# Graph attention on one core: first loads on two queues, zeros ahead of the first product, a two-column opening of the count banks, and GpSimd waiting for matmuls itself

## What was changed

The first two weight matrices come as a quarter and three quarters, one on SyncE's queue and the other on ScalarE's; the sources of the edges are loaded later. Fourteen matmuls of zeros stand ahead of the first product. The transposes of the edge numbers move from behind its second chunk to behind its first. `prepare_biases` is cut in two, and the picks go behind the first round; the preparation of sources and keys goes behind the split of the fourth weight. Four A products instead of two precede the first round. The first eight window numbers are written before the reduction. Each round's bank is opened with 2 columns instead of 314. In the second block GpSimd waits for the matmuls' own semaphore, and TensorE's waits and signals for it go.

```diff
--- before.py
+++ after.py
@@ -44,7 +44,9 @@
 BLK_SHIFT = 17
 BLK_MUL = (1 << BLK_SHIFT) // SB + 1
 assert all((n * BLK_MUL) >> BLK_SHIFT == n // SB for n in range(N)) and N * BLK_MUL < 1 << 24
-CONSTS = 9
+CONSTS = 8
+
+WARM = 14
 SCALE = float(D) ** -0.5
 BIG = 1e30
 COUNT_SCALE = 4.0
@@ -92,9 +94,9 @@
     for h in range(H):
         if h:
             items += [(("M", h, m), 12) for m in range(KT)]
-        items += [(("uw", h, 0), 16)] + ([(("dots", 0, 0), 1)] if h == 0 else [])
-        items += [(("A", h, 0), 12), (("turn", h, 0), 2)]
-        items += [(("A", h, m), 12) for m in range(1, KT)] + [(("vs", h, 0), 8), (("B", h, 0), 12)]
+        items += [(("uw", h, 0), 16)] + [(("A", h, m), 12) for m in range(KT)]
+        items += [(("vs", h, 0), 8), (("turn", h, 0), 2)] + ([(("dots", 0, 0), 1)] if h == 1 else [])
+        items += [(("B", h, 0), 12)]
         if h == H - 1:
             items += [(("rows", 0, 0), 4), (("rows", 1, 0), 4)]
         items += [(("B", h, m), 12) for m in range(1, KT)]
@@ -102,7 +104,7 @@
 
 
 
-HEAD_START, TAIL = 42, 12
+HEAD_START, TAIL = 62, 12
 ITEMS = sequence()
 TOTAL = sum(n for _, n in ITEMS)
 
@@ -207,15 +209,15 @@
         dst_in, src_in, bias_in, row_in = sem("dst_in"), sem("src_in"), sem("bias_in"), sem("row_in")
         x_in = [sem(f"x_in{k}") for k in range(len(X_PARTS) + 1)]
         raw_in = [sem(f"raw_in{j}") for j in range(RAWS)]
-        first_in = [[sem(f"first_in{j}{c}") for c in range(KT)] for j in range(2)]
-        pad_done, consts, tiny_done = sem("pad_done"), sem("consts"), sem("tiny_done")
+        first_in = [[sem(f"first_in{j}{c}") for c in range(2)] for j in range(2)]
+        pad_done, consts, tiny_done, zero_done = sem("pad_done"), sem("consts"), sem("tiny_done"), sem("zero_done")
         step_d, dw_done, gt_done, vals_done, rng_done = (sem("dve_step"), sem("dw_done"), sem("gt_done"),
                                                          sem("vals_done"), sem("rng_done"))
         stats_done, var_done, std_done, norm_done = sem("stats_done"), sem("var_done"), sem("std_done"), sem("norm_done")
         h_done, gt_read = sem("h_done"), sem("gt_read")
         first_hi, first_lo, w_hi_done, w_lo_done, eye_added = (sem("first_hi"), sem("first_lo"), sem("w_hi_done"),
                                                                sem("w_lo_done"), sem("eye_added"))
-        bias_ready = sem("bias_ready")
+        bias_ready, picks_ready = sem("bias_ready"), sem("picks_ready")
         m0_done, m0_taken = sem("m0_done"), sem("m0_taken")
         prod_done, prod_free, b_part, b_hi, b_lo = (sem("prod_done"), sem("prod_free"), sem("b_part"), sem("b_hi"),
                                                     sem("b_lo"))
@@ -258,17 +260,15 @@
                 rows = dram["L"][r * KW * WIN:(r + 1) * KW * WIN, :].rearrange("(k d) (a c) -> (d a) k c", k=KW, a=BLK)
                 sp.dma_start(rows, logs[r % LOG_SLOTS][:, :, :]).then_inc(logs_stored[r % LOG_SLOTS], 16)
 
-            for c in range(KT):
-                for n in range(2):
-                    m, h = LOADS[n]
-                    sp.dma_start(raw[n][:, c, :], io[NAMES[m]][h][:, c, :]).then_inc(first_in[n][c], 16)
-                if c == 0:
-                    sp.dma_start(dst_i[:, :], io["dst"]).then_inc(dst_in, 16)
-                    sp.dma_start(src_i[:, :], io["src"]).then_inc(src_in, 16)
+            m, h = LOADS[0]
+            sp.dma_start(raw[0][:, 0, :], io[NAMES[m]][h][:, 0, :]).then_inc(first_in[0][0], 16)
+            sp.dma_start(dst_i[:, :], io["dst"]).then_inc(dst_in, 16)
+            sp.dma_start(raw[0][:, 1:KT, :], io[NAMES[m]][h][:, 1:KT, :]).then_inc(first_in[0][1], 16)
             load(2)
             for n, name in enumerate(("bq", "bk", "bv", "bs")):
                 sp.dma_start(bias[:, n, :], io[name]).then_inc(bias_in, 16)
             load(3)
+            sp.dma_start(src_i[:, :], io["src"]).then_inc(src_in, 16)
             load(4)
             sp.wait_ge(pad_done, 3)
             sp.dma_start(vs_rows[4:5, :], io["blin"].rearrange("(o d) -> o d", o=1)).then_inc(row_in, 16)
@@ -312,6 +312,7 @@
                 return nc.gpsimd.iota(out, pattern=pattern, base=base, channel_multiplier=step,
                                       allow_small_or_imprecise_dtypes=True)
 
+            nc.gpsimd.memset(zero16[:, :], 0.0).then_inc(zero_done, 1)
             nc.gpsimd.memset(xs[:, NT - 1, :], 0.0).then_inc(pad_done, 1)
             nc.gpsimd.memset(keep["ident"][:, :], 1.0).then_inc(pad_done, 1)
             pool.wait_ge(pad_done, 2)
@@ -325,16 +326,16 @@
             iota(up[:, :], [[CB, TB]], 1, 1).then_inc(consts, 1)
             iota(down[:, :], [[-CB, TB]], CH, -1).then_inc(consts, 1)
             iota(iota_col[:, :], [[1, SBP]]).then_inc(consts, 1)
-            nc.gpsimd.memset(zero16[:, :], 0.0).then_inc(consts, 1)
             nc.gpsimd.memset(tiny[:, :], NONE).then_inc(tiny_done, 1)
 
+            for w in range(WIN_SLOTS):
+                iota(win_iota[:, w, :], [[1, P]], w * P).then_inc(win_keys, 1)
             pool.wait_ge(vals_done, 1)
             nc.gpsimd.partition_all_reduce(rng[:, :, :].rearrange("p a w -> p (a w)"),
                                            vals[:, :, :].rearrange("p a w -> p (a w)"), CB, RMAX).then_inc(rng_done, 1)
-            for w in range(NW):
-                if w >= WIN_SLOTS:
-
-                    pool.wait_ge(win_done, (w - WIN_SLOTS) // KW + 1)
+            for w in range(WIN_SLOTS, NW):
+
+                pool.wait_ge(win_done, (w - WIN_SLOTS) // KW + 1)
                 iota(win_iota[:, w % WIN_SLOTS, :], [[1, P]], w * P).then_inc(win_keys, 1)
 
         @block.scalar
@@ -380,9 +381,12 @@
                                           bank[:, 0:2 * KT].rearrange("p (m k) -> p k m", k=2))
                 last.then_inc(prod_free, 1)
 
+            m, h = LOADS[1]
+            act.dma_start(raw[1][:, 0, :], io[NAMES[m]][h][:, 0, :]).then_inc(first_in[1][0], 16)
+            act.dma_start(raw[1][:, 1:KT, :], io[NAMES[m]][h][:, 1:KT, :]).then_inc(first_in[1][1], 16)
             for c in range(KT):
                 for n in range(2):
-                    act.wait_ge(first_in[n][c], 16)
+                    act.wait_ge(first_in[n][min(c, 1)], 16)
                     nc.scalar.copy(w_hi[n][:, c, :], raw[n][:, c, :]).then_inc(first_hi, 1)
             for n in range(2, HIS):
                 split_hi(n)
@@ -448,11 +452,15 @@
 
             def prepare_biases():
                 dve.wait_ge(bias_in, 64)
-                dve.wait_ge(consts, 4)
+                dve.wait_ge(consts, 2)
                 for n, (group, at) in enumerate(((0, 0), (1, 2), (2, 0), (2, 2))):
                     hi, lo = bias_r[:, :, group, at], bias_r[:, :, group, at + 1]
                     step(nc.vector.tensor_copy(hi, bias[:, n, :]))
-                    nc.vector.tensor_tensor(lo, bias[:, n, :], hi.bitcast(F32), ALU.subtract)
+                    last = nc.vector.tensor_tensor(lo, bias[:, n, :], hi.bitcast(F32), ALU.subtract)
+                last.then_inc(bias_ready, 1)
+
+            def prepare_picks():
+                dve.wait_ge(consts, 4)
 
                 step(nc.vector.tensor_scalar(quarter[:, :], row_number[:, :], 32.0, None, ALU.is_ge))
                 for a in (64, 96):
@@ -466,25 +474,17 @@
                     nc.vector.tensor_scalar(out[:, :], ones[:, :], pick[:, n:n + 1], None, ALU.mult)
                 step(nc.vector.tensor_tensor(bkq[:, :], bias[:, 0, :], bias[:, 1, :], ALU.mult))
                 nc.vector.tensor_reduce(bkq4[:, :], bkq[:, :].rearrange("p (h c) -> p h c", h=H), AX_X,
-                                        ALU.add).then_inc(bias_ready, 1)
+                                        ALU.add).then_inc(picks_ready, 1)
 
             first_lo_of(0)
             dve.wait_ge(dst_in, 16)
             step(nc.vector.tensor_scalar(dw_i[:, :], dst_i[:, :], WIN.bit_length() - 1, None, ALU.arith_shift_right))
             nc.vector.tensor_copy(dwf[:, :], dw_i[:, :]).then_inc(dw_done, 1)
-            first_lo_of(1)
-            nc.vector.tensor_copy(dstf[:, :], dst_i[:, :])
-            dve.wait_ge(src_in, 16)
-            step(nc.vector.tensor_copy(srcf[:, :], src_i[:, :]))
-            step(nc.vector.tensor_scalar(blk_i[:, :], srcf[:, :], float(BLK_MUL), None, ALU.mult))
-            first_lo_of(2)
-            step(nc.vector.tensor_scalar(blk_i[:, :], blk_i[:, :], BLK_SHIFT, None, ALU.arith_shift_right))
-            step(nc.vector.tensor_copy(blk[:, :], blk_i[:, :]))
-            first_lo_of(3)
+            for c in range(1, KT):
+                first_lo_of(c)
+            prepare_biases()
             add_eye()
             split_lo(2)
-            prepare_biases()
-
             dve.wait_ge(gt_done, 1)
             for b in range(TB):
                 nc.vector.tensor_reduce(ends[:, b, 0:1], gps[b], AX_X, ALU.min)
@@ -507,6 +507,12 @@
```

(33 more changed lines are left out.)

## What the kernel has to compute

```python
h = relu(layernorm(x))                       # x: 1250 x 512, float32
q, k, v = h @ Wq + bq, h @ Wk + bk, h @ Wv + bv      # 4 heads of 512
alpha = (q[dst] * k[src]).sum(-1) / sqrt(512)        # 41250 edges
attn = exp(alpha - segment_max(alpha, dst)[dst])     # softmax over the edges of a node
attn = attn / segment_sum(attn, dst)[dst]
agg = segment_sum(attn[:, :, None] * v[src], dst).reshape(1250, 2048)
x_attn = agg + h @ Wskip + bskip
y = x_attn @ Wlin + blin + x_attn[:, :512]
out = x + gamma * (y - mean(y)) / sqrt(var(y) + 1e-5) + beta
```

## Baseline

| what | before |
|---|---|
| time, median of 3 | 1104.38 us |
| the profiled execution: time, span | 1103.92 us, 1102.2 us |
| TensorE matmuls, busy | 1069.4 us (97%) |
| VectorE, ScalarE, GpSimd, busy | 520.5, 325.2, 45.2 us |
| 0 to 46 us: TensorE busy, granted clock, DMA | 28.15 us, 0.92, 248 GB/s |
| 46 to 90 us: TensorE, VectorE busy | 44.00, 35.71 us of 44.00 |
| 180 to 225 us: TensorE, VectorE busy | 45.00, 28.51 us of 45.00 |

### Its profile

How to read it: one execution, slowest core, us unless ns; L and a number is a source line. 1 busy time by engine, 2 the same in 40 slices (tenths; PEclk the granted TensorE clock), 3 DMA queues, 4 the chain that set the end, 5 groups by cost and what they waited for, 6 DMA issues and landing times. The chain is left out here.

```text
span 1102.2 us, 16387 instructions
## 1 busy us (share of the span) xinstructions
PE 1069.4 (97%) x5563; PEld 872.7 (79%) x5563; DVE 520.5 (47%) x974; ACT 325.2 (30%) x534; POOL 45.2 (4%) x119
## 2 busy tenths in 40 slices
PE   6799999989999999999999999999999999999996
PEld 4587877767888888888888888888888888888885
DVE  5687867524033444422344444134444422455667
ACT  5334354421322222242222223322222232222322
POOL 1200000000000000000000000000000000140000
PEclk9899999989999999999999999999999999999999
DMA  8395453210011111000111110101111100311121
GB/s 317 109 280 189 161 193 118 76 55 4 36 62 62 46 46 46 26 22 38 61 46 46 46 46 23 38 23 61 46 46 46 46 0 0 116 46 46 47 84 56
DMA packets 30698, 78.80 MB, mean 71 GB/s; under 512 B 3215, under 2 KB 13705, under 8 KB 27334
## 3 DMA queue, kind: packets, MB, share of 16 engines
q1 hardware_dynamic: 28966, 68.46, 19.0%
q0 software_dynamic: 1696, 9.90, 2.5%
HBM read 60.97 MB, written 17.38 MB: 71 GB/s over the span
## 5 line engine op out<-in xcount | busy, mean ns | idle before, releaser
L69 PE MATMUL sps<-hT_hi,qt_hi 128*128 128x512 f32 (+1 forms) x480 | 178.4, 372 | 0.0
L71 PE MATMUL sps<-hT_hi,qt_lo 128*128 128x512 f32 (+1 forms) x480 | 169.9, 354 | 0.0
L70 PE MATMUL sps<-hT_lo,qt_hi 128*128 128x512 f32 (+1 forms) x480 | 169.1, 352 | 0.0
L69 PE MATMUL wps<-g_hi,pt_hi 128*128 128x512 f32 (+1 forms) x400 | 157.0, 393 | 0.0
L70 PE MATMUL wps<-g_lo,pt_hi 128*128 128x512 f32 (+1 forms) x400 | 156.0, 390 | 0.0
L71 PE MATMUL wps<-g_hi,pt_lo 128*128 128x512 f32 (+1 forms) x400 | 155.9, 390 | 0.0
L1095 DVE TENSOR_TENSOR pt_lo<-tps,pt_hi 128x512 fp32r<-128x512 f32 (+1 forms) x120 | 66.5, 557 | 166.4 <-ACT pt_hi L980 89.4
L980 ACT CAST pt_hi<-tps 128x512 fp32r<-128x512 f32 (+1 forms) x120 | 57.3, 481 | 265.9 <-PE tps L836 265.9
L71 PEld LDWEIGHTS sps<-hT_hi,qt_lo 128*128 128x128 f32 x480 | 90.8, 189 | 13.5
L70 PEld LDWEIGHTS sps<-hT_lo,qt_hi 128*128 128x128 f32 x480 | 91.2, 190 | 10.8
L69 PEld LDWEIGHTS sps<-hT_hi,qt_hi 128*128 128x128 f32 x480 | 90.9, 189 | 10.5
(11 more groups left out here) (221 smaller groups left out, 1575.4 us busy)
## 6 DMA issues: line engine op xcount, KB each, us to landing
logs_in<-log_counts SPq DMA_DIRECT2D x40, 625.0 KB, 3.9
log_counts<-log_round SPq DMA_DIRECT2D x40, 157.0 KB, 3.1
raw<-in_Wv SPq DMA_DIRECT2D x4, 1024.0 KB, 5.0
raw<-in_Ws SPq DMA_DIRECT2D x4, 1024.0 KB, 6.2
M_all<-m_out SPq DMA_DIRECT2D x16, 256.0 KB, 3.2
A_all<-o_a SPq DMA_DIRECT2D x16, 256.0 KB, 3.2
a_raw<-A_all POOLq DMA_DIRECT2D x4, 1024.0 KB, 5.1
raw<-in_Wl SPq DMA_DIRECT2D x3, 1024.0 KB, 8.4
```

The lines of the kernel that those rows point to most:

```text
L69: nc.tensor.matmul(out, l_hi, r_hi, start=start, stop=False, skip_group_check=True)
L70: nc.tensor.matmul(out, l_hi, r_lo, start=False, stop=False, skip_group_check=True)
L71: return nc.tensor.matmul(out, l_lo, r_hi, start=False, stop=stop, skip_group_check=True)
```

## Measured

Run time went down by 1.5%.

The changed kernel takes 1087.82 us (median of 4 runs, 1086.74 to 1088.28) against 1104.83 us for the kernel before on the same chip: a ratio of 0.9848, 95% interval 0.9835 to 0.9861, some 17 us less.

What follows compares the result with a forecast made beforehand. TensorE, busy 97% of the span, was taken to bound the kernel. First stage 9.5, counts 3.3 and second stage 2.2 us sum to 15 us, from 1104.4 to 1089.4 us; predicted 1089.5 us, range 1085 to 1095.

Steps and rivals of the forecast that it cites:

- GpSimd's waits: Second block: GpSimd waits for the matmuls instead of TensorE waiting for its own and signalling; about 2.2 us return.
- opening of the banks: Counts: 2 columns instead of 314 open each of 40 rounds, weights still loaded; 0.08 us saved each, 3.3 us.
- first stage: Work up to the counts: fewer waits and less slow-clock time on TensorE, net of new waits, about 9.5 us.
- the bias wait: First stage: TensorE's 3.9 us idle for the bias arithmetic should go, as biases are split before the identity is added.
- The later slow stretches shrink from two to one: First stage, after the first matmuls: one slow-clock stretch on TensorE instead of two, with no size of its own.
- The zeros warm the clock, worth about 2 us: Start of the first stage: zero matmuls spare the first matmuls the slow clock (0.63 us each), about 2 us.
- The first product ends where it did: First stage: the zeros' gain is offset by waiting for larger load pieces, so the first product's end stays unchanged.
- The second chunk: First product: the larger pieces land together, so TensorE waits about 3 us for its second chunk.
- the forecast wait of 4 us: Between bias rows and first A product: new wait, as the second operand's split stands behind window arithmetic on VectorE.
- I expect no wait there: First one-hots: early window numbers and four A products ahead of the counts remove the wait, 5.8 us before.
- The strongest doubt: 768 KB pieces land some 5 us later, delay VectorE's chain and make VectorE the limit; near 1105 us; within 0.2%: 0.03.

## Afterwards

### Why the prediction was right

The main cause of the 17 us is the new order of the work ahead of the counts: with it alone the kernel took 1095.68 us against 1104.21, 8.5 us, about half. TensorE bounds this kernel (97% busy), so what returns is its idle time, and with it the slow clock that came behind the idle time. With the order alone it no longer waits 3.9 us for the biases and waits 1.2 instead of 5.8 us for one-hots, while its wait ahead of the first A product grows from 1.3 to 3.7 us: 6.1 us less idle in all. It also has one stretch behind such waits with matmuls of 512 columns 0.43 instead of 0.23 us apart, where the kernel before had two; by these distances that is some 2 us more, an estimate. The one-hots come sooner because GpSimd writes the window numbers before its reduction, and TensorE needs them later because four A products stand ahead of the counts. Both are needed: with the numbers behind the reduction again the changed kernel took 1091.86 us, with two products ahead 1093.36 us, each of them 0.4 to 0.6% slower than the changed kernel. The rest is two parts that cost TensorE time of its own: GpSimd's waits in the second block, alone worth 5.0 us (1099.23 us), and the two-column opening of the banks, alone timed as 5.0 us (1099.26 us).

The traces add up more closely than the times. At the first matmuls of the second block the new order alone is 7.6 us ahead of the kernel before, the two-column opening alone 3.4 us, together 11.0; the changed kernel is 10.9 us ahead there, and gains 4.8 us behind it, where the waits are.

The prediction said 1089.5 us, and 1087.82 was measured. Its sum was good in part by luck, because misses of opposite sign cancelled: by the traces the first stage was forecast 2.0 us too high and GpSimd's waits 2.6 us too low.

- First stage, forecast as 9.5 us from the order, the loads and the zeros together. The order alone gave 8.5 us as timed and 7.6 us in the trace, and the changed kernel 7.5 us in the trace (10.9 less the 3.4 of the opening). The waits that the prediction named, 3.9 + 5.8 - 4, give 5.7 us; the rest of the 9.5 was left to the slow stretches, without a price. Right: the bias wait goes, and a new one opens ahead of the first A product, since the split of its second operand stands behind the window arithmetic on VectorE; that product starts at 28.1 to 28.2 us with either set of loads.
- "The later slow stretches shrink from two to one": with the order alone that is what the trace shows. The changed kernel has none in the first block: its granted clock is 1.00 from 0 to 46 us and from 46 to 60 us, where it was 0.92 and 0.90.
- "The zeros warm the clock, worth about 2 us": this failed. The zeros end at 5.6 us, TensorE then idles 3.0 us for the first split, and the next matmuls stand 0.43 us apart (1.2 GHz) until 13.05 us, as the first ones did before. With the same zeros and the window numbers behind the reduction the first three starts stood 0.34 and 0.23 us apart and then 0.43 from 9.13 us on, so the clock had risen to 2.4 GHz and fell after the idle time of 2.7 us. With the same zeros and two products ahead of the counts the matmuls stood 0.43 us apart until 11.06 us.
- "The first product ends where it did": this failed. With quarters and three-quarters on two queues the data of the first product came some 1.7 us later; it started at 8.3 to 8.6 us in three kernels with these loads, at 6.6 to 6.9 us in five with the old ones, and ended 2.4 us later (22.95 us instead of about 20.5). The second chunk was waited for 0.4 us and not 3. The delay cost nothing, because the A product waits for VectorE until 28.2 us anyway: the forecast wait of 4 us ahead of it measured 1.4 us, and 3.1 us with the old loads. With loads and zeros both undone the kernel took 1087.65 us, the same ratio to the kernel before as with them (0.9847 and 0.9848). So these two parts together paid nothing; neither was undone alone. The Trainium skill, "DMA: Bandwidth & Descriptors", section "Issuing engines are not separate DMA queues", says that transfers of several issuing engines share the same 16 DMA engines and that a second issuer saves only the time to start them. The trace agrees: the DMA engines were busy all the time from 4 to 8 us (share 1.0), and the first splits on ScalarE started at 6.62 and 7.15 us instead of 3.77 and 5.52 us.
- "I expect no wait there" for the one-hots: in the first round there was none, but 2.2 us were left in later rounds, in four pieces, as TensorE's first rounds are now short and VectorE must also do a weight split and the picks between them. The picks behind the first round cost another 1.0 us that was not foreseen.
- The opening of the banks was mis-sized as a term: 0.08 us each was forecast from a weight load as the floor (3.3 us, though 40 times 0.08 is 3.2), and 0.10 us was measured (0.14 us to the next start before, 0.04 after), 4.0 us for 40 rounds, of which 3.4 us were left at the end of the first block with the opening alone. The weight load is no floor here: its record takes 0.10 us, and the next matmul starts 0.04 us behind the opening. The Trainium skill, "TensorE: Matmul & The Clock Gate", section "Back-to-back issue gap", gives for a matmul by itself about 60 cycles at 2.4 GHz, 25 ns, for up to 64 columns, and N / 2.4 + 2.5 ns above. An estimate from that for this step is 133 ns down to 25 ns, 0.11 us saved, and the trace is near it. The timed gains of the three parts alone sum to 8.5 + 5.0 + 5.0 = 18.5 us, and together without the new loads they gave 16.6 us. The 1.9 us between them are what the order alone and the opening alone gained in the second block (0.7 and 1.2 us between the spans), where the granted clock was 0.93 from 220 to 243 us instead of 0.85; neither changes anything there, so that part of their times is luck as far as is known.
- GpSimd's waits were mis-sized as a term: 2.2 us forecast, 4.8 us in the traces and 5.0 us timed. The prediction took part of TensorE's visible idle time, 3.1 us. A wait for its own last matmul costs the overlap with that matmul as well, which the profile counts as busy: a matmul of 512 columns takes 0.40 us there, and the next normally starts 0.23 us behind it. By the starts the waits cost 0.54 us at one place and 0.66 us at the other in each of four heads.

The strongest doubt, that later data would push VectorE's chain back by 5 us, didn't come true: the second split on VectorE starts at 19.08 us, and at 19.25 us before.

### What to carry to other kernels

Where one engine is busy all the time, look at which wait ends last at the point where it resumes, and bring forward only what that wait needs; here data that came sooner or later by 2 us ahead of a fixed meeting point changed nothing. Let the engine with time to spare wait for the matmuls' semaphore rather than let TensorE wait for itself and signal, and price such a wait by the distance between starts, not by the idle time shown. Zeros that ended 2.7 to 3.0 us ahead of the first real matmul bought nothing here; whether zeros that reach up to it would, no run shows.

### What the runs showed of the hardware

- After GpSimd's partition reduction its next iota started 8.0 us after the reduction's end in the kernel before (33.6 to 41.56 us) and 10.2 us after it with the window numbers put back, with nothing in the profile that it waited for. The Trainium skill, "GPSIMD Engine Reference", section "2.1 Instruction dispatch", tells of about 6 us, without an instruction in the profile, at the first call of freshly loaded code; whether that is what stands here no run shows, but small work for other engines belongs ahead of such an instruction.
- The granted clock of a long stretch can hide a slow piece: it reads 1.00 for 0 to 46 us of the changed kernel, while ten of its matmuls between 9.21 and 13.05 us stood 0.43 us apart. The distance between starts is the surer sign.
- An idle stretch of about 3 us doesn't always bring the clock down: after 3.06 us (the old loads in the changed kernel) the next twelve-matmul products ran at 0.23 us a start, while with the order alone, after 3.72 us, TensorE came to the counts 1.6 us later (40.83 instead of 39.20 us) for the same work.
